# Row maxima of the latent attention from 128 query rows at a time

## The edit

The row-maximum matmul takes 128 query rows by all 128 partitions, high and low query part together, in place of 112 query rows by 64 partitions with the high part alone. A batch has 7 x 3 = 21 pieces in place of 8 x 3 = 24. The copy `qb3` of the high part goes, and the maxima are laid out as 7 x 128. The steps at which pieces are issued stay the same, so the last pieces of the old order fall away.

```diff
-PIECES = 3 * LH // 2
+RT = LR // P
+PIECES = 3 * RT
...
-        qb3 = sb("qb3", [P, 2, LR], F16, where=p5)
-        rmp = sb("rmp", [2 * T, 3 * LH // 2], where=p5)
-        rmx = sb("rmx", [2 * T, LH // 2], where=p5)
-        rmn = sb("rmn", [LH // 2, 2 * T], F16, where=p5)
+        rmp = sb("rmp", [P, PIECES], where=p5)
+        rmx = sb("rmx", [P, RT], where=p5)
+        rmn = sb("rmn", [RT, P], F16, where=p5)
...
-                k, j, rows = n // 3, n % 3, slice(DC * (n % 2), DC * (n % 2) + DC)
+                k, j = n // 3, n % 3
...
-                pe.matmul(PS[0:2 * T, j, 0:S // 3], (qb2, qb3)[n % 2][rows, slot, 2 * T * k:2 * T * (k + 1)],
-                          khi[rows, slot, j * (S // 3):(j + 1) * (S // 3)], start=True, stop=True).then_inc(c_mm, 1)
+                pe.matmul(PS[:, j, 0:S // 3], qb1[:, slot, P * k:P * (k + 1)],
+                          khi[:, slot, j * (S // 3):(j + 1) * (S // 3)], start=True, stop=True).then_inc(c_mm, 1)
...
-                pe.transpose(PS[0:LH // 2, 2, 0:2 * T], rmx[:], ident[0:2 * T, 0:2 * T]).then_inc(c_mt, 1)
+                pe.transpose(PS[0:RT, 2, 0:P], rmx[:], ident[:]).then_inc(c_mt, 1)
...
-                    if prepare is not None and 0 <= n - ROWS_AT < PIECES // 2:
-                        for k in range(2):
-                            row_scores(prepare, 1 - slot, 2 * (n - ROWS_AT) + k)
+                    if prepare is not None:
+                        for k in range(max(0, 2 * (n - ROWS_AT)), min(PIECES, 2 * (n - ROWS_AT) + 2)):
+                            row_scores(prepare, 1 - slot, k)
...
-                high = src[DC * slot:DC * slot + DC]
-                v.tensor_copy(qb3[DC:P, slot, :], high)
-                v.tensor_copy(qb2[0:DC, slot, :], high).then_inc(c_qb, 1)
+                v.tensor_copy(qb2[0:DC, slot, :], src[DC * slot:DC * slot + DC]).then_inc(c_qb, 1)
...
-                    v.tensor_reduce(rmp[:, n:n + 1], PS[0:2 * T, n % 3, 0:S // 3], AX, ALU.max).then_inc(c_mr, 1)
+                    v.tensor_reduce(rmp[:, n:n + 1], PS[:, n % 3, 0:S // 3], AX, ALU.max).then_inc(c_mr, 1)
```

More of the change, by code:

```diff
@@ L1411, in max_row @@
                 act.wait_ge(c_mt, b + 1)
-                act.mul(rmn[:], PS[0:LH // 2, 2, 0:2 * T], -1.0).then_inc(c_mn, 1)
+                act.mul(rmn[:], PS[0:RT, 2, 0:P], -1.0).then_inc(c_mn, 1)
                 act.wait_ge(c_mn, b + 1)
-                act.dma_start(qb2[DC:DC + 1, slot, :].rearrange("o (k n) -> o k n", k=LH // 2), rmn[:]).then_inc(c_row[slot], 16)
+                act.dma_start(qb2[DC:DC + 1, slot, :].rearrange("o (k n) -> o k n", k=RT), rmn[:]).then_inc(c_row[slot], 16)
             def latent_exp(b, slot, nth, prepare):
```

## The computation

```python
q_r = jnp.einsum('bshq,hqr->bhsr', q_big, W_qr)
k_r = jnp.einsum('bld,hdr->bhlr', kv_r, W_kr)
scores = jnp.einsum('bhsr,bhlr->bhsl', q_r, k_r)
attn = jax.nn.softmax(scores, axis=-1)
ctx_c = jnp.einsum('bhsl,bld->bhsd', attn, kv_r)
```

## The kernel as it stood

| what | value |
|---|---|
| time, median of 3 | 1452.19 us (1451.41 to 1452.35) |
| profiled execution | 1450.99 us, span 1449.2 us |
| TensorE busy | 1186.2 us, 82% of the span |
| VectorE busy | 1017.0 us, 70% |
| ScalarE, GpSimd busy | 568.1 us, 492.4 us |
| row-maximum matmuls (L1054) | 384, 112.1 us busy, 430 ns each |
| their reductions (L1777) | 384, 234.7 us busy, 672 ns each |

### Its profile

How to read it: one execution, slowest core, us unless ns; L and a number is a source line. 1 busy time by engine, 2 the same in 40 slices (tenths; PEclk the granted TensorE clock), 3 DMA queues, 4 the chain that set the end, 5 groups by cost and what they waited for, 6 DMA issues and landing times.

```text
span 1449.2 us, 29509 instructions
## 1 busy us (share of the span) xinstructions
PE 1186.2 (82%) x11128; PEld 580.1 (40%) x11128; DVE 1017.0 (70%) x1339; ACT 568.1 (39%) x901; POOL 492.4 (34%) x326
## 2 busy tenths in 40 slices
PE   6787899786555557676999989999999999999981
PEld 3576444334444445442444323333333333333340
DVE  4665567478798999735566667777777777788348
ACT  3222211345565667621232224444444444444410
POOL 1000000400000000002644527777777777776500
PEclk9786899978676777888999969999999999999995
DMA  7000000031222222112111100000000000000000
GB/s 241 1 1 1 0 1 1 0 80 51 55 68 69 68 68 80 30 62 68 51 51 51 36 11 11 12 11 11 11 11 11 14 17 11 11 0 0 1 11 26
DMA packets 39062, 47.53 MB, mean 33 GB/s; under 512 B 14092, under 2 KB 29484, under 8 KB 38996
## 3 DMA queue, kind: packets, MB, share of 16 engines
q1 hardware_dynamic: 38740, 46.55, 11.5%
q10 hardware_dynamic: 256, 0.03, 0.0%
HBM read 40.72 MB, written 3.72 MB: 31 GB/s over the span
## 4 chain that ended last, share of the span: by engine, by line
PE 38%; POOL 19%; DVE 18%; issue 16%; ACT 7%; POOLq 1%; DMA 0%; DVEq 0%; ACTq 0%; SPq 0%
POOL psm L601 7%; POOL psm L604 4%; PE PS L994 4%; PE PS L1003 3%; PE PS L1077 3%; PE PS L1099 2%; DVE rotc L1651 2%; POOL kvr L591 2%; PE PS L1067 2%; DVE rotb L1651 2%; PE PS L1014 2%; PE PS L891 2%; POOL kvr L592 2%; POOL kvp L586 1%; PE PS L758 1%
## 5 line engine op out<-in xcount | busy, mean ns | idle before, releaser
L1423 ACT ACTIVATE pe<-PS 125x448 f32<-125x448 f32 x384 | 202.6, 547 | 267.1 <-PE PS L1068 253.8
L1777 DVE TENSOR_REDUCE rmp<-PS 112x1 f32<-112x500 f32 x384 | 234.7, 672 | 56.5 <-PE PS L1054 56.5
L1077 PE MATMUL PS<-pe,kvr 125*64 125x448 f32 x768 | 187.2, 567 | 3.3 <-ACT pe L1423 3.3
L601 POOL TENSOR_TENSOR psm<-pe 125x896 f32<-125x896 f32 x64 | 135.0, 2110 | 121.2 <-ACT pe L1423 120.7
L891 PE MATMUL PS<-rotc,rotb 64*64 64x56 f32 x4096 | 97.9, 273 | 66.8 <-DVE sq L1661 57.9
L1067 PE MATMUL PS<-qb,khi 128*125 128x448 f16 x384 | 149.8, 390 | 2.2 <-DMA qb<-rmn 2.2
L604 POOL TENSOR_TENSOR psm<-psm,pe 125x896 f32<-125x896 f32 x64 | 133.0, 2078 | 41.4 <-ACT pe L1423 39.1
L1068 PE MATMUL PS<-qb,klo 65*125 65x448 f16 x384 | 136.7, 356 | 0.0
L570 POOL MEMSET pick<- 128x128 f32 x1 | 0.2, 209 | 390.4 <-DVE xT L1716 390.4
L891 PEld LDWEIGHTS PS<-rotc,rotb 64*64 64x64 f32 x4096 | 93.0, 185 | 83.9 <-issue 83.8
L1054 PE MATMUL PS<-khi,qb 64*112 64x500 f16 x384 | 112.1, 430 | 3.6 <-DVE qb L1769 3.2
(11 more groups left out here) (299 smaller groups left out, 2051.5 us busy)
## 6 DMA issues: line engine op xcount, KB each, us to landing
frac<-time_scratch SPq DMA_DIRECT2D x64, 224.0 KB, 3.7
kvx<-in_ctx_dram SPq DMA_DIRECT2D x16, 375.0 KB
uh<-ua SPq DMA_DIRECT2D x32, 64.0 KB, 3.3
lwq<-in_Lwq_dram SPq DMA_DIRECT2D x16, 128.0 KB, 2.0
lwo<-in_Lwo_dram SPq DMA_DIRECT2D x16, 128.0 KB, 2.1
y_scratch<-yo SPq DMA_DIRECT2D x64, 28.0 KB
yT<-y_scratch SPq DMA_DIRECT2D x4, 448.0 KB, 4.7
lwc<-in_Lwc_dram SPq DMA_DIRECT2D x16, 96.0 KB, 2.0
```

Source lines behind the costliest of these rows:

```text
L601: g.tensor_tensor(psm[:, k % 2, :, :], tiles[0], tiles[1], ALU.add).then_inc(c_pa, 1)
L1077: mm = pe.matmul(PS[DC * hf:DC * hf + DC, 6, 0:NT], kvr[:, slot, j, DC:2 * DC], pe3[:, (2 * j + hf) % 6, :], start=j == 0, stop=j == KT - 1)
L1423: act.activation(pe3[:, n % 6, :], PS[0:KP, 3 + n % 3, 0:NT], ACT.Exp).then_inc(c_ex, 1)
L1777: v.tensor_reduce(rmp[:, n:n + 1], PS[0:2 * T, n % 3, 0:S // 3], AX, ALU.max).then_inc(c_mr, 1)
```

## A guess before measuring

TensorE was taken to set the pace of the latent attention, busy 32.45 of 32.90 us a batch. Fifteen batches at 1.7 us (25 us) plus about 2 us in the first gave 27 us saved: 1425 us, range 1416 to 1439.

## Measured

Faster: a run takes 1.7% less time than it did.

The changed kernel took 1427.23 us (median of 4, 1424.01 to 1427.85) against 1452.11 us before (1451.41 to 1452.35): ratio 0.9825, 95% interval 0.9808 to 0.9842, 24.9 us faster. The forecast was 1425 us, 1416 to 1439.

What follows compares the result with a forecast made beforehand.

Steps and rivals of the forecast that it cites:

- the 0.08 us by which the old pair is shorter: First pair of a burst on TensorE: rises from 0.35 to 0.42 us, which the wait for VectorE swallows.
- the sum: Whole kernel: fifteen batches at 1.7 us give 25 us, the first batch about 2 us; 27 us saved, 1425 us.
- The four bursts that wait and the fifth: TensorE, each batch: near 0.18 us saved per waiting burst, minus 0.04 for the split one; 0.7 us a batch.
- The pieces that go: End of a batch on TensorE: last waiting pair and half the pair before it go, about 1.0 us.
- The first batch: Paced by VectorE's reductions alone: three fewer of 0.59 us, about 2 us saved.
- The copy that VectorE loses: VectorE: the copy that goes lies off the path; no time given for it.
- The rival for a slower kernel: TensorE: full-row pieces' weight loads stay exposed, 0.14 us each, adding 44 us against 27 saved, about 1469 us; chance 0.05.
- forecast of about 0.21 us for a piece on all rows: TensorE: a row-maximum matmul with all rows takes about 0.21 us, at the pitch of the full-row scores.

## Afterwards

### Why the prediction was right, and which step was not

**The main cause.** TensorE sets the pace of the latent attention, and the change shortens its work there by 1.6 us a batch (32.82 to 31.23 us), in 15 batches. A piece is one row-maximum matmul; a burst is two pairs of pieces, each with a score step of two matmuls behind it, and the value matmuls that close it; a batch has six bursts. Three parts make up the gain, read from two more kernels, each with a part of the change:

| part | how it is read | us a batch |
|---|---|---|
| three pieces fewer | 21 pieces of 128 rows, still on halves: last burst 2.96 to 2.12 us, less 0.11 of new waiting | 0.73 |
| 128 weight columns instead of 112 | the same kernel: the five other bursts, each 0.06 us shorter | 0.30 |
| all partitions instead of halves | 24 pieces of 112 rows on all partitions: batch 32.82 to 32.27 us | 0.55 |

They add up to 1.58 us, and the runs' times agree: all partitions alone gained 9.2 us, 21 pieces of 128 rows on halves 17.9 us, together 27.1; the split of the latter into pieces and columns is read from its rows, not from a run of its own; both together, with the removed copy put back, gained 27.3 us on the same chip.

**Why the halves cost more, although they overlap.** Two half-array pieces that nothing holds take 0.35 us together, and 0.56 us when all are put on the same half, which made the kernel 10.7 us slower. Full pieces take 0.43 us a pair. But in a burst of four, the fourth piece waits for VectorE to free one of the three PSUM banks in both kernels, 1.19 us after the burst's start before and 1.16 after. So the 0.08 us by which the old pair is shorter were lost in that wait, as forecast. Even against pieces that all use one half, where no piece waits, the overlap saves only 0.10 us in such a burst (3.06 to 2.96), though it saves 0.21 in a pair that nothing holds.

What counts is what follows the wait. With blocks of 128 rows in both forms, the score behind a half-array piece starts 0.32 us after the piece, and its weight load begins no sooner than that; behind a full piece it starts after 0.22 us, and its load begins 0.14 us earlier, under the piece. The score's second matmul then follows after 0.19 instead of 0.24 us. These are 0.15 us, and the burst is 0.14 us shorter (2.90 to 2.76).

The Trainium skill, "TensorEngine Tiling (Array Packing)", Key Properties, says that tiles execute loads and matmuls in parallel, and that changing the tiling mode drains the engine. The traces agree on both counts: two matmuls of 415 ns on two halves fill 0.42 us, and the score behind the last piece of a burst starts 0.32 us after that piece with a change of mode and 0.22 without. With all pieces on one half, where no mode changes between them, the two loads of a pair, 123 ns each, lie within 0.17 us, so the second does load under the first piece.

**Terms of the sum.** The four bursts that wait and the fifth, which a sum of the denominators splits, were forecast at 0.7 us a batch; four times 0.20 (2.96 to 2.76) less 0.08 (the split burst, 3.53 to 3.61) is 0.72. The pieces that go were forecast at 1.0; the last burst fell from 2.96 to 1.99, 0.97. The first batch, which VectorE paces, was forecast at about 2 us; its reductions fell from 14.14 to 12.38 us, 1.76. The copy that VectorE loses was forecast to lie off the path, and put back it cost nothing that the times can show (ratio 0.9827 with it, 0.9825 without). The rival for a slower kernel, that each full-row piece leaves a weight load of 0.14 us exposed, did not come about: full pieces of 128 rows take 0.43 us a pair, 0.215 each.

**The steps that failed.** First, the sum had no term for time given back: with the row-maximum pieces gone from the end of the batch, the value matmul there waits 0.28 us for ScalarE's exponential instead of 0.18. Hence 1.6 us instead of 1.7. Second, the forecast of about 0.21 us for a piece on all rows, taken from the full-row scores, put the gain down to the rows alone. It holds only for blocks of 128 query rows: with 24 pieces of 112 rows on all partitions a pair took 0.47 us instead of 0.43 and the burst 2.82 instead of 2.76, and the kernel gained 9.2 us, where 14 had been expected from the whole 0.20 us a burst. The 128 columns are worth 0.30 us a batch of their own, which the forecast had booked under the rows. The total came out close because the change brings both, not because the sum told them apart.

### What to carry to other kernels

Two matmuls on halves of the array keep their whole overlap only where nothing else holds the second (0.21 us a pair here, but 0.10 in a burst that waits). Where a bank must be freed first, look at what follows the wait: here a full-array piece let the next full-array weights load under it, a half-array piece did not. A pipelined matmul's busy time tells neither (it rose by 3 us here while the kernel gained 25): read from start to start.

### What the runs showed that was not expected

All weight loads of the row-maximum matmuls (lowest/median/highest ns), before and after:

```profile
L1054 PEld LDWEIGHTS PS<-khi,qb x384: 122/123/209, 837.0 to 1342.4; 64*112 64x112 f16 x192
```

```profile
L1054 PEld LDWEIGHTS PS<-khi,qb x336: 94/97/150, 839.1 to 1318.8; 128*128 128x128 f16 x168
```

Weight loads of 128 columns in 16 bits took 97 ns on all partitions and 93 ns on half of them, loads of 112 columns 129 and 123 ns, and the score's loads of 125 columns a median of 136 ns in the changed kernel. So the largest block loads fastest. The Trainium skill, "TensorE: Matmul & The Clock Gate", section "Weight-path perf modes — Fast Weight Load (FWL) and DoubleRow", states that a fast weight load is on when the number of weights is 128 and the type is not FP32, measured at about 2x. The traces agree on the number of weights, as 128 columns are fast and 112 and 125 are not. The gain here is 1.3x between blocks of 112 and 128 columns (129 over 97 ns), or 1.5x per column (1.15 against 0.76 ns), and these numbers decide.

The time of the part ahead of the change also moves: the first row-maximum matmul came at 837.1 us in the profile before and at 839.1 after, though of the code ahead of it only one copy of 0.39 us is gone. Why is not shown. The spans of the two profiles differ by 23.1 us, less than 15 x 1.59 + 1.76 = 25.6 us; counted from that matmul to the end, 612.1 and 587.0 us, they differ by 25.1.
